# Graph network, last stage: results in blocks of 128 nodes in order, made between the groups of homes

**Profile.** How to read it: one execution, slowest core, us unless ns; L and a number is a source line. 1 busy time by engine, 2 the same in 40 slices (tenths; PEclk the granted TensorE clock), 3 DMA queues, 4 the chain that set the end, 5 groups by cost and what they waited for, 6 DMA issues and landing times.

```text
span 1273.1 us, 45100 instructions
## 1 busy us (share of the span) xinstructions
PE 1026.3 (81%) x18475; PEld 965.8 (76%) x18475; DVE 968.2 (76%) x3462; ACT 574.4 (45%) x1030; POOL 831.0 (65%) x817
## 2 busy tenths in 40 slices
PE   4585619997868987888679877999988998988896
PEld 3473419997868977888679877999988998986555
DVE  7688868977766886697568667988998987886614
ACT  2540005564534544555346544665655665664110
POOL 2777777777777777777777777777777777400000
PEclk9556659998988998899789988999999999999597
DMA  5371012203211321322033103231211111102270
GB/s 207 105 268 30 21 28 76 67 20 96 71 36 49 82 52 35 81 61 62 14 83 79 42 15 88 65 79 47 48 37 37 36 23 40 26 14 116 123 238 16
DMA packets 129229, 86.28 MB, mean 68 GB/s; under 512 B 57108, under 2 KB 126203, under 8 KB 128632
## 3 DMA queue, kind: packets, MB, share of 16 engines
q1 hardware_dynamic: 101916, 69.51, 18.6%
q0 software_dynamic: 25792, 13.26, 4.6%
q10 hardware_dynamic: 1308, 0.55, 0.2%
HBM read 39.42 MB, written 43.82 MB: 65 GB/s over the span
## 4 chain that ended last, share of the span: by engine, by line
POOL 62%; issue 20%; PE 12%; DVE 4%; DMA 1%; ACT 1%; POOLq 0%; DVEq 0%; SPq 0%; ACTq 0%
POOL placed L556 62%; PE bank L1356 3%; PE bank L1257 1%; PE bank L1261 1%; PE bank L1259 1%; PE bank L1340 1%; PE bank L1331 1%; PE bank L1286 1%; PE bank L1238 1%; PE bank L1292 1%; DVE hot L953 1%; DMA place_list<-place_i 0%; PE bank L1400 0%; PE bank L1270 0%; ACT hid L657 0%
## 5 line engine op out<-in xcount | busy, mean ns | idle before, releaser
L556 POOL DMA_INDIRECT placed<-rows,places x797 | 817.0, 1025 | 260.8 <-issue 242.5
L953 DVE TENSOR_SCALAR hot<-number,tile 128x128 bf16<-128x128 uint16 x1800 | 352.5, 271 | 41.5 <-DMA tile<-placed 41.5
L647 ACT ACTIVATE hotT<-bank 128x1024 bf16<-128x1024 bf16 (+2 forms) x229 | 231.5, 1011 | 265.7 <-PE bank L1238 262.7
L1257 PE MATMUL bank<-V,hotT 128*128 128x128 bf16 x2700 | 305.4, 223 | 0.0
L1259 PE MATMUL bank<-U,hotT 128*128 128x128 bf16 x2700 | 304.1, 222 | 0.0
L1261 PE MATMUL bank<-Cw,rowT 128*128 128x128 bf16 x2700 | 303.1, 222 | 0.0
L962 DVE SCALAR_TENSOR_TENSOR hid_rest<-bank,hid 128x512 f32<-128x512 f32 (+2 forms) x229 | 155.7, 680 | 109.2 <-ACT hid L657 103.6
L657 ACT ACTIVATE hid<-bank 128x512 bf16<-128x512 f32 (+2 forms) x229 | 136.0, 594 | 224.9 <-PE bank L1261 212.5
L1286 PE MATMUL bank<-hid,hot 128*128 128x64 bf16 (+1 forms) x2700 | 121.1, 195 | 123.0 <-DVE hid L976 108.9
L1286 PEld LDWEIGHTS bank<-hid,hot 128*128 128x128 bf16 x2700 | 99.9, 99 | 128.3 <-DVE hid L976 113.3
L1257 PEld LDWEIGHTS bank<-V,hotT 128*128 128x128 bf16 x2700 | 195.1, 100 | 0.3
(11 more groups left out here) (210 smaller groups left out, 979.4 us busy)
## 6 DMA issues: line engine op xcount, KB each, us to landing
blocks_out<-A SPq DMA_DIRECT2D x30, 490.0 KB
A<-blocks_out SPq DMA_DIRECT2D x6, 2450.0 KB, 14.8
placed<-fill SPq DMA_DIRECT2D x9, 1600.0 KB, 12.8
tile<-placed SPq DMA_DIRECT2D x222, 64.0 KB
placed<-rows,places POOLq DMA_INDIRECT x797
ea_in<-in_edge_attr_dram SPq DMA_DIRECT2D x19, 184.0 KB
ea_in<-in_edge_attr_dram SPq DMA_DIRECT2D x11, 176.0 KB
ea_in<-in_edge_attr_dram SPq DMA_DIRECT2D x3, 192.0 KB
```

The source lines that it names most:

```text
L556: pool.indirect_dma_start(out=placed, in_=rows[:, m % RR, c, :], in_offset=None, out_offset=bass.IndirectOffsetOnAxis(ap=index, axis=0)).t ...
L647: nc.scalar.activation(hotT[:, k % 2, 0:2 * n * P], ps_hotT[k % 2][:, 0:2 * n * P], ACT.Copy).then_inc(s_hotTc, 1)
L953: ins = v.tensor_scalar(hot[:, k % RH, side, c, :], number[:, at:at + P], who, None, ALU.is_equal)
L1257: nc.tensor.matmul(to, hotT[:, k % 2, c * P:(c + 1) * P], V[:, j, t, :], start=c == 0 and t == 0, stop=False)
```

**Starting point.**

| | us |
|---|---|
| median of 3 runs | 1274.64 |
| the profiled execution, its own time | 1276.09 |
| its span in the profile | 1273.1 |
| PE busy | 1026.3 (81%) |
| DVE busy | 968.2 (76%) |
| ACT busy | 574.4 (45%) |
| POOL busy | 831.0 (65%) |

**Task.**

```python
def mlp(h, W1, b1, W2, b2): return relu(h @ W1 + b1) @ W2 + b2

past, future = src, dst
flow = concat([[x[future], x[past], ea], [x[past], x[future], ea]])
total = segment_sum(mlp(flow, Wf1, bf1, Wf2, bf2), concat([future, past]), N)
x1 = layernorm(x + mlp(total, Wn1, bn1, Wn2, bn2))

summed = segment_sum(x1[src], dst, N)
cnt = segment_sum(ones, dst, N)
mean = summed / maximum(cnt, 1)
out = layernorm(x1 + relu(concat([x1, mean]) @ W + b))
```

**Change tried.** Node blocks become 128 nodes in order (node = 128 j + p). With that a block needs at most a few neighbouring groups, and `LN2` becomes a list of seven results, made as groups are done: blocks (17, 25), (0, 2), (2, 5), (5, 8), (8, 10), (10, 13), (13, 17). The first needs groups 6 to 8, and one more is made after each further group. `products(n)` on TensorE and `result(n)` on VectorE are interleaved with the groups. The own products move from behind the sixth group to behind the third; all turns of x1 come before all own products, and the copy out of PSUM to `x1T` puts the columns in node order (a write at a stride of 25 elements). Since x1 itself is then wanted in the new order too, an identity beside the first part of `Wself` carries its rows through the same products into `own_x1`. The output is stored block by block, 128 bytes a node, and the one-element memset that signalled each group's sum is gone.

```diff
-LN2 = [(0, 9), (9, 18), (18, 25)]
+
+
+
+def blocks_after(n):
+    ready = []
+    for b in range(NB):
+        need = {(c // HOME) // UNITS for node in (b * P, min(N, b * P + P) - 1) for c in (node + SHIFT, max(0, node + SHIFT - P + HOME))}
+        need = set(range(min(need), min(GROUPS - 1, max(need)) + 1))
+        if max(A_ORDER.index(g) for g in need) == n:
+            ready.append(b)
+    return ready
+
+
+LN2 = []
+for _n in range(GROUPS):
+    _ready = blocks_after(_n)
+    if _n >= KEPT - 1:
+        _ready = [b for o in range(_n + 1) for b in blocks_after(o) if _n == KEPT - 1 or o == _n]
+        assert sorted(_ready) == list(range(min(_ready), max(_ready) + 1))
+        LN2.append((min(_ready), max(_ready) + 1))
+FIRST_OUT = KEPT - 1
+assert len(LN2) == GROUPS - FIRST_OUT and sum(c - a for a, c in LN2) == NB
...
-    Wself_parts = sb("Wself_parts", [XP, PARTS, F], bf16)
+    Wself_parts = sb("Wself_parts", [XP, PARTS, 2 * F], bf16)
...
     x1p = sb("x1p", [P, NB, XW], bf16)
+    own_x1 = sb("own_x1", [P, NB, 2 * F])
+    nei_win = sb("nei_win", [P, MW])
+    phase[0] = fourth_phase
     hT = sb("hT", [HW, 2, 512])
     uT = sb("uT", [HW, 2, 512])
-    x1T = sb("x1T", [XP, 2, 512], bf16)
-    nei_win = sb("nei_win", [P, MW])
-    x1W = xn
+    fourth_phase.close()
+
+    phase[0] = third_phase
+    x1T = sb("x1T", [XP, NP], bf16)
     third_phase.close()
...
-            sp.dma_start(out.rearrange("(p j) f -> p j f", j=NB)[:, j0:j1, :], y[0:FULLX, j0:j1, :]).then_inc(s_out, 16)
-        sp.wait_ge(s_out, 16 * len(LN2))
+            full = min(j1, N // P)
+            sp.dma_start(out[j0 * P:full * P, :].rearrange("(j p) f -> p j f", p=P), y[:, j0:full, :]).then_inc(s_out, 16)
+            if full < j1:
+                sp.dma_start(out[full * P:N, :], y[0:N - full * P, full, :]).then_inc(s_out, 16)
+        sp.wait_ge(s_out, 16 * (len(LN2) + 1))
...
         def copy_x1T(q):
             j0, nj = CHUNKS[q]
             act.wait_ge(s_x1T, q + 1)
-            if q >= 2:
-                act.wait_ge(s_x1W, q - 1)
-            nc.scalar.activation(x1T[:, q % 2, 0:nj * P], bank[6 + q % 2][:, 0:256].bitcast(bf16)[0:XP, 0:nj * P], ACT.Copy).then_inc(s_x1Tc, 1)
+            nc.scalar.activation(x1T[:, :].rearrange("f (p j) -> f j p", j=NB)[:, j0:j0 + nj, :],
+                                 bank[6 + q % 2][:, 0:256].bitcast(bf16)[0:XP, 0:nj * P].rearrange("f (j p) -> f j p", j=nj), ACT.Copy).then_inc(s_x1Tc, 1)
 
         for q in range(NC):
             copy_x1T(q)
-            if q:
-                copy_x1W(act, q - 1)
-        copy_x1W(act, NC - 1)
+        for q in range(NC):
+            copy_x1W(act, q)
...
-        nc.scalar.activation(x1W[:, j0:j0 + nj, :], bank[2 + q % 2][:, 0:nj * F].rearrange("p (j f) -> p j f", j=nj), ACT.Copy).then_inc(s_x1Wc, 1)
+        nc.scalar.activation(own_x1[:, j0:j0 + nj, :], bank[2 + q % 2][:, 0:nj * 2 * F].rearrange("p (j f) -> p j f", j=nj), ACT.Copy).then_inc(s_x1Wc, 1)
...
-        mark(v.tensor_copy(Wself_parts[:, 0, :], Wself[:, :]))
+        mark(v.memset(Wself_parts[:, 0, F:2 * F], 0.0))
+        mark(v.tensor_copy(Wself_parts[:, 0, 0:F], Wself[:, :]))
         link(v.tensor_scalar(number[:, P:2 * P], number[:, 0:P], float(P), None, ALU.add))
-        mark(v.tensor_tensor(rest, Wself[:, :], Wself_parts[:, 0, :], ALU.subtract))
+        for t in range(PARTS):
+            mark(v.tensor_copy(Wself_parts[t * F:(t + 1) * F, 0, F:2 * F], ident[t * F:(t + 1) * F, t * F:(t + 1) * F]))
...
-        for n, g in enumerate(A_ORDER):
+        def add_sums(n):
+            g = A_ORDER[n]
             dve.wait_ge(s_nei, n + 1)
+            if n:
+                dve.wait_ge(s_neic, n)
             made = bank[n % 2]
             spans = [(SUPERS[s][0] * HOME, A_AT[s], a_width(s)) for s in SUPERS_OF[g]]
-            for to, first, w in spans:
+            for to, first, w in spans[:-1]:
                 dve.wait_ge(s_chain, chain[0])
                 mark(v.tensor_tensor(nei_win[:, to:to + w], nei_win[:, to:to + w], made[:, first:first + w], ALU.add))
+            to, first, w = spans[-1]
             dve.wait_ge(s_chain, chain[0])
-            v.memset(warm[0:1, :], 0.0).then_inc(s_neic, 1)
-            dve.wait_ge(s_neic, n + 1)
-
-        dve.wait_ge(s_sum, 1)
-        mark(v.tensor_copy(verdict[:, 0:5], bank[7][0:1, 0:5]))
-        link(v.tensor_scalar(verdict[:, 5:6], bank[7][0:1, 5:6], float(E), None, ALU.not_equal))
-        link(v.tensor_reduce(out=verdict_all[:, :], in_=verdict[:, :], axis=AX, op=ALU.add))
-        v.tensor_scalar(flag[:, :], verdict_all[:, :], 0.5, None, ALU.is_lt).then_inc(s_flag, 1)
-        dve.wait_ge(s_x1Wc, NC)
-        for n, (a, c) in enumerate(LN2):
+            v.tensor_tensor(nei_win[:, to:to + w], nei_win[:, to:to + w], made[:, first:first + w], ALU.add).then_inc(s_neic, 1)
+
+        def result(n):
+            a, c = LN2[n]
             m = len(LN1) + n
+            if n == 0:
+                dve.wait_ge(s_x1Wc, NC)
             dve.wait_ge(s_np, n + 1)
-            made = bank[4 + n][:, 0:(c - a) * SW].rearrange("p (j f) -> p j f", j=c - a)
+            made = bank[4 + n % 2][:, 0:(c - a) * SW].rearrange("p (j f) -> p j f", j=c - a)
             link(v.tensor_scalar(stat[:, 0:1, a:c].rearrange("p a j -> p j a"), made[:, :, F:SW], 1.0, None, ALU.max))
             link(v.reciprocal(stat[:, 1, a:c], stat[:, 0, a:c]))
             link(v.tensor_tensor(y[:, a:c, :], made[:, :, 0:F], across(stat[:, 1, a:c], c - a), ALU.mult))
-            link(v.tensor_tensor(y[:, a:c, :], y[:, a:c, :], x1W[:, a:c, :], ALU.add))
-            link(v.scalar_tensor_tensor(y[:, a:c, :], y[:, a:c, :], 0.0, x1[:, a:c, :], ALU.max, ALU.add))
+            link(v.tensor_tensor(y[:, a:c, :], y[:, a:c, :], own_x1[:, a:c, 0:F], ALU.add))
+            link(v.scalar_tensor_tensor(y[:, a:c, :], y[:, a:c, :], 0.0, own_x1[:, a:c, F:2 * F], ALU.max, ALU.add))
             centre(m, a, c, y)
             spread(m, a, c)
             scale(m, a, c, y).then_inc(s_y, 1)
+
+        for n in range(GROUPS):
+            add_sums(n)
+            if n == FIRST_OUT:
+                dve.wait_ge(s_sum, 1)
+                mark(v.tensor_copy(verdict[:, 0:5], bank[7][0:1, 0:5]))
+                link(v.tensor_scalar(verdict[:, 5:6], bank[7][0:1, 5:6], float(E), None, ALU.not_equal))
+                link(v.tensor_reduce(out=verdict_all[:, :], in_=verdict[:, :], axis=AX, op=ALU.add))
+                v.tensor_scalar(flag[:, :], verdict_all[:, :], 0.5, None, ALU.is_lt).then_inc(s_flag, 1)
+            if n > FIRST_OUT:
+                result(n - 1 - FIRST_OUT)
+        result(len(LN2) - 1)
...
-            pe.wait_ge(s_x1Tc, q + 1)
+            pe.wait_ge(s_x1Tc, NC)
             if q >= 2:
                 pe.wait_ge(s_x1Wc, q - 1)
             for j in range(nj):
                 for t in range(PARTS):
-                    last = nc.tensor.matmul(bank[2 + q % 2][:, j * F:(j + 1) * F], x1T[:, q % 2, j * P:(j + 1) * P], Wself_parts[:, t, :],
+                    w = 2 * F if t == 0 else F
+                    last = nc.tensor.matmul(bank[2 + q % 2][:, 2 * j * F:2 * j * F + w], x1T[:, (j0 + j) * P:(j0 + j + 1) * P], Wself_parts[:, t, 0:w],
                                             start=j == 0 and t == 0, stop=j == nj - 1 and t == PARTS - 1)
             last.then_inc(s_x1W, 1)
 
-        OWN_AT = KEPT + PREFETCH - 1
+        def products(n):
+            a, c = LN2[n]
+            pe.wait_ge(s_neic, FIRST_OUT + n + 1)
+            if n < 2:
+                pe.wait_ge(s_y0, NC)
+            else:
+                pe.wait_ge(s_y, n - 1)
+            for j in range(a, c):
+                at = (j - a) * SW
+                last = nc.tensor.matmul(bank[4 + n % 2][:, at:at + SW], nei_win[0:XP, SHIFT + j * P:SHIFT + (j + 1) * P], Wnei[:, :], start=True, stop=True)
+            last.then_inc(s_np, 1)
+
         for n in range(GROUPS):
             neighbours(n)
-            if n == OWN_AT:
-                turn_x1(0)
+            if n == FIRST_OUT:
                 for q in range(NC):
-                    if q + 1 < NC:
-                        turn_x1(q + 1)
+                    turn_x1(q)
+                for q in range(NC):
                     own(q)
                 pe.wait_ge(s_checks, 1)
                 nc.tensor.matmul(bank[7][0:1, 0:6], ones[:, 0:1], checks[:, :], start=True, stop=True).then_inc(s_sum, 1)
-        pe.wait_ge(s_neic, GROUPS)
-        pe.wait_ge(s_y0, NC)
-        cols = nei_win[0:XP, SHIFT:MW].rearrange("f (p j) -> f j p", j=NB)
-        for n, (a, c) in enumerate(LN2):
-            if n == 2:
-                pe.wait_ge(s_x1Tc, NC)
-            for j in range(a, c):
-                at = (j - a) * SW
-                last = nc.tensor.matmul(bank[4 + n][:, at:at + SW], cols[:, j, :], Wnei[:, :], start=True, stop=True)
-            last.then_inc(s_np, 1)
+            if n > FIRST_OUT:
+                products(n - 1 - FIRST_OUT)
+        products(len(LN2) - 1)
```

(13 more changed lines are left out.)

**Estimate beforehand.** The prediction took TensorE to set the pace of the last 70 us. Tail -11.6, Wnei products +4.3 and own products +2.7 gave -4.6 us, about -4 after copy losses: 1270.5 us, between 1265.5 and 1276.5.

**Effect.** New time over old: 1.0055, so slower.

The kernel after takes 1280.38 us (median of 6 runs, 1278.99 to 1282.56) against 1273.87 us for the kernel before (6 runs, 1272.3 to 1276.39): ratio 1.0055, 95% interval 1.0044 to 1.0066. The change makes the kernel 6.5 us slower; 1270.5 us was forecast.

What follows compares the result with a forecast made beforehand.

Steps and rivals of the forecast that it cites:

- the block of own products: Turns, strided copies and own products, moved ahead of later groups: 8 us estimated instead of 5.3, so 2.7 us more.
- some loss to slower strided copies: Allowance for the strided copies to x1T, which takes the forecast gain from 4.6 to about 4 us.
- the tail: Stretch behind the last neighbour group: only two small results left there, about 12 us instead of 23.6, 11.6 us less.
- the products between the groups: 18 blocks of Wnei products on TensorE: 0.12 us an instruction without the stride, 4.3 us added, or 8.7 if not.
- the other side: Slower case, chance 0.08: products keep 0.48 us a block, x1T copies double, clock halves; about 10 us more, ending at 1280.
- the prediction's sum: Whole change: -11.6 for the tail, +4.3 for Wnei products, +2.7 for own products, together -4.6 us.

**Why the prediction was wrong.**

**The main cause.** The seven copies of the turned x1 rows out of PSUM took 14.6 us, because the new node order made them write lone bf16 elements 50 bytes apart: 2.33 us of ScalarE's time for 512 columns, against 0.58 us before. All seven stand in one chain, since every own product (the product of x1 with Wself) now needs all of them, and TensorE waits behind it. With only the writes put side by side, which leaves out the node order, the seven took 3.5 us and the kernel 1270.05 us instead of 1280.38 us: 10.3 us less, more than the whole loss of 6.5 us. With the node order kept and the writes grouped in runs of four neighbours they took 4.6 us and the kernel 1269.86 us. Holding back the loads that run beside the copies changed nothing: 14.58 us with the DMA engines idle, and 1281.83 us in the one run.

**The step that failed: the block of own products.** This is the stretch in which TensorE turns the x1 rows, ScalarE copies them and TensorE multiplies them. The prediction put it at 8 us, 2.7 us more than before, for all turns and strided copies ahead of all products, and took another 0.6 us off the gain for "some loss to slower strided copies". No row of it gives the price of a strided copy. The block lasted 18.8 us, 13.5 us more. With the copies side by side it lasted 7.5 us, so the allowance for the new order was large enough, and the strided write was the term mis-sized: 11.1 us for the seven copies (14.6 against 3.5 us), not 0.6.

The trace of before had a warning: in the opening stage the same engine wrote x's columns at the same stride of 25, in fp32, and 512 columns took 1.02 us there. It warned of the direction, not of the size. By that row the seven copies would have come to about 6.6 us, an estimate from six at 1.02 us and the short one at 0.46 us, which is 3 us more than side by side.

**What was right: the tail.** Two small results behind the last group were to take 3.4 and 3.7 us, and the tail 12 us instead of 23.6. The first takes 3.2 us (1268.57 to 1271.75), the second 3.5 us (1271.75 to 1275.28), and the tail 11.3 us. From the last group to the first result 0.6 us pass, where 0.8 were forecast, and from the last result to the end 3.9, where 4.2 were.

**What was right: the products between the groups.** The products of the neighbours' sums (nei_win) with Wnei were expected at 0.12 us an instruction once nei_win is read without a stride, 4.3 us in all. They add 3.6 us to TensorE's chain, 0.09 to 0.11 us an instruction, against 0.24 us with the stride, both with the clock near its full level (0.96 before, 1.00 after). So the stride had been the limit, as argued from the unstrided products that took 0.235 us at half clock. A window of the kernel before, behind the one at 0.96, says so outright (us; busy time of PE, PEld, DVE, ACT, POOL; granted clock; DMA share; GB/s):

```profile
1255.00:1260.00 5.00, 5.00 (x22) 5.00 (x23) 3.84 (x12) 0.75 (x2) 0.00 (x0) 0.50 0.01 3
```

At half the clock the strided products took 0.23 us, no longer than at 0.96.

**A term that was missing: the clock behind the block.** Before, the block of own products kept TensorE busy for 4.36 of 5.2 us and the granted clock stayed at 1.00, its upper level of 2.4 GHz:

```profile
1231.70:1236.90 5.20, 4.36 (x104) 3.67 (x102) 0.62 (x2) 4.58 (x14) 0.00 (x0) 1.00 0.56 168
```

Now turns wait for copies, the engine is busy for 6.59 of 19 us, and the clock falls in the block; the neighbour group that follows runs at 0.69, a mix of 2.4 and 1.2 GHz, and takes 6.05 us instead of 4.15. The prediction had the falling clock only in its sentence on the other side. It is not a matter of the long copies alone: with the copies side by side the group behind the block had 0.62 and took 6.77 us. The turns can't be put between the own products as before, since in the new order each product reads columns of all seven copies. Whether other work between them would keep the clock wasn't tried.

**The other side.** The prediction's sentence on how the kernel could become slower named 1280 us, but by adding three things: products that stay slow, copies twice as long, and the clock lost. The products did get fast, the clock cost 1.9 us, and the copies were four times as long, not twice. The time agreed by chance, the reasons only in part.

**With the copies mended** the change is worth about what was forecast, and part of that is luck. With the writes in runs of four it gains 4.8 us (1269.86 against 1274.67 us, ratio 0.9962, interval 0.9947 to 0.9976); the prediction's sum was 4.6 us, or about 4. In that run's trace the tail is 12.6 us shorter, and the products between the groups cost 3.6 and the block 3.5 us more: 5.5 us gained. The groups themselves take 2.8 us more, a term that the sum did not have: 1.9 in the one behind the block, which takes 6.04 us, and 0.9 in the first three. So from the first group to the end of the span only 2.7 us are gained. The other 2.1 us lie outside that stretch: the time is 1.9 us longer than the span, against 3.0 before, and the rest lies ahead of the groups. No run shows the cause of either. The plan of the change gains time, and one access pattern in it cost more than the plan gained.

The Trainium skill, "SBUF — State Buffer", section "Door 1: The DMA port swizzle", says that SBUF has lines of 16 bytes, that "each access that crosses to a new line pays a penalty", and that bf16 may therefore be strided up to 8 elements. The runs agree in direction: at a stride of 2 elements a copy took 0.63 us (0.53 side by side), at 25 elements 2.33 us; with runs of four, where only every fourth element starts a new line or nearly so, 0.67 us. The Trainium skill gives no price there, and the runs show no fixed one for a new line: 512 lone bf16 elements cost 1.8 us more than side by side, while copies of 512 lone fp32 elements, 100 bytes apart, took 1.02 us in all. The Trainium skill, "ScalarE: Activation LUTs", section "What ACT_TABLE_LOAD costs", gives 186 ns + 0.833 ns an element for an activation with immediate scale and bias; an estimate from these figures is 0.61 us for 512 columns. That agrees with the contiguous copy's mean record of 0.60 us, and is far off for the strided one (2.33 us of busy time, a mean record of 2.76 us).

**What to carry to other kernels.**

When a change of data order makes one access contiguous, look for the access that pays for it: here the weight loads got rid of a stride (0.24 to 0.12 us an instruction) and a copy took it over (0.58 to 2.33 us). Look for an instruction of the same pattern anywhere in the trace, rather than price the new form by the old one; if its element width differs, as here, it shows the direction, and the size is still to be measured. And if a reorder is needed, let the innermost loop run over the elements that become neighbours: here it was the same data at the same addresses, at 0.67 us instead of 2.33.

**What the runs showed of the hardware.**

- ScalarE copies of 512 bf16 columns from PSUM to SBUF, 97 partitions, per copy from the busy time of six: 0.53 us side by side, 0.63 us at a stride of 4 bytes, 0.67 us in runs of 8 bytes every 50 bytes, 2.33 us as lone elements every 50 bytes. The price isn't one per jump: 512 jumps to lone elements cost 1.8 us more than none, 128 jumps to runs of four only 0.14 us more, while 128 jumps to lone elements, in a copy of 128 columns, cost about 0.46 us more (records of 0.73 and 0.27 us).
- A stride of 25 elements cost a copy of fp32 (100 bytes, 32 partitions) less than one of bf16 (50 bytes, 97 partitions): 1.02 against 2.33 us for 512 columns. Whether the width of the element, the distance in bytes or the number of partitions makes that difference wasn't tried.
- fp32 products whose stationary operand was read at a stride of 100 bytes took 0.24 us an instruction at a granted clock of 0.96, and 0.23 us at 0.50 (22 in 5.00 us), so half the clock cost them nothing; read contiguously, they took 0.11 to 0.12 us at 1.00 (16 in 1.87 us busy, 1.71 us on the chain).
- The granted clock fell from 1.00 to 0.50 in a block in which TensorE was busy for 5.40 of 7.5 us (copies side by side), and cost the next group 2.6 us (6.77 instead of 4.15); it stayed at 1.00 in the block of before, with 4.36 of 5.2 us.
